# Batch 0 enters its feed-forward part during attention heads 30 and 31; the tail of a transformer block reordered

## The diff under test

- Chunks 0 to 3 are transposed during head 30 (chunk 0) and head 31 (chunks 1 to 3), and DVE then makes their shifted, scaled tokens and their mixes (`front`), reading the transposed tokens in PSUM directly. Each chunk keeps its mix in storage of its own, so that none waits for a product. What is left of these chunks in the tail is their three products, relu, square, sigmoid and the gate.
- For chunks 4 to 7 the copy of the transposed tokens from PSUM (`xT`) goes: ACT scales the shifted tokens from PSUM, DVE mixes from PSUM.
- The four output products of batch 1 stand in a row on PE. The row norms of its exponential map come from DVE's statistics and not from ACT's accumulations, and square roots in the tail come from steps on DVE (on POOL for the last norm of chunks 0 to 5) and not from ACT's Sqrt.
- The attention norm and its residual are one multiply-add on DVE (`fold`, x + v * scale); the row constant that this leaves out (`less`) is put into the bias of the last norm. ACT scales batch 1's rows into tokens and does the last norm's rows; DVE does all last adds, POOL none.
- In heads that share out a head's inverse or make a late root, the reciprocal is cut in eight pieces between the maxima.

The diff, cut to the new lines of its core; old lines but for the constants are left out:

```diff
-X1_POOL = 2
-OUT_POOL = 7
+HALF_B = 2 * CB
+OWN_RSTD = 6
...
-FIRST_TURN = 12
+TURNS = {(HEADS - 2, 12): 0, (HEADS - 1, 2): 1, (HEADS - 1, 7): 2, (HEADS - 1, 12): 3}
...
+        mixed = [vT, mixed_y[:, 0], mix_prev[:, 1], mixed_y[:, 1]] + [mixed_work[:, c % 2] for c in range(BC)]
+        squared = [square[:, 2:4, :], shares[3][:, 0:KT, :]]
...
+            def out_scale(first, n):
+                cols = slice(first * CB, (first + n) * CB)
...
+                pool.wait_ge(f_bn, first + n)
+                nc.gpsimd.tensor_tensor(a, even, odd, ALU.subtract)
...
+                for _ in range(ROOT_STEPS):
+                    link(nc.gpsimd.tensor_tensor(t, y, y, ALU.mult))
+                    link(nc.gpsimd.tensor_tensor(t, t, x, ALU.mult))
+                    link(nc.gpsimd.tensor_scalar(t, t, -0.5, 1.5, ALU.mult, ALU.add))
+                    link(nc.gpsimd.tensor_tensor(y, y, t, ALU.mult))
+                link(nc.gpsimd.tensor_tensor(t, mean, y, ALU.mult))
+                nc.gpsimd.tensor_tensor(bias, less, t, ALU.subtract).then_inc(f_scale_pool, 1)
+            out_scale(0, BC)
+            out_scale(BC, 2)
...
+            def scaled_rows(dst, src, c, done):
+                for j in range(CB):
+                    blk = c * CB + j
+                    last = nc.scalar.activation(dst(j), src[:, blk, :], ACT.Identity, scale=sc["rstd"][:, blk:blk + 1],
+                                                bias=sc["bias"][:, blk:blk + 1])
+                last.then_inc(done, 1)
+            def to_tokens(c):
+                act.wait_ge(e_rstd, c // 2 - 1)
+                act.wait_ge(f_tr, c - 1)
+                scaled_rows(lambda j: token[:, c % 2, j, :], x_sb, c, f_token)
+            def previous(c):
                 act.wait_ge(f_tr, c + 1)
                 after(act, f_mix, 2 * (c - 1))
...
+                if c + 1 < CHUNKS:
+                    nc.scalar.activation(edge[:, c % 2, :], ps[:, 4:6, CT - 1:CT].rearrange("p k o -> p (k o)"),
+                                         ACT.Copy).then_inc(f_edge, 1)
+                for w in (1, 0):
                     for k in range(KT):
...
+                        last = nc.scalar.activation(mix_prev[:, c % 2, w, k, 1:CT], ps[:, 4 + k, 0:CT - 1], ACT.Copy,
                                                     scale=omu_sb[:, w, k:k + 1])
                     last.then_inc(f_prev, 1)
...
+            def relu(c):
                 after(act, f_sq, c * KT)
                 for dt in range(KT):
                     act.wait_ge(f_k, c * KT + dt + 1)
                     nc.scalar.activation(square[:, dt, :], ps[:, 2 + dt, :], ACT.Relu).then_inc(f_relu, 1)
...
+            def squares(c):
+                if c == 1:
+                    act.wait_ge(s_att, QC * HEADS // KH)
+                after(act, f_kv, (c - 1) * 2)
                 for dt in range(KT):
                     act.wait_ge(f_relu, c * KT + dt + 1)
...
+                    nc.scalar.activation(squared[c % 2][:, dt, :], square[:, dt, :], ACT.Square).then_inc(f_sq, 1)
             def gate(c):
                 act.wait_ge(f_r, c + 1)
                 after(act, f_o, c - 1)
                 nc.scalar.activation(vT[:, c % 2, :, :], ps[:, 0:2, :], ACT.Sigmoid).then_inc(f_sig, 1)
+            def finish(c):
+                if c < OWN_RSTD:
+                    act.wait_ge(f_scale_pool, c // BC + 1)
+                else:
+                    act.wait_ge(f_scale, c - OWN_RSTD + 1)
+                scaled_rows(lambda j: y_sb[:, c * CB + j, :], y_sb, c, f_norm)
+            nc.scalar.activation(first_exp[:, :], zero_col[:, 0:1], ACT.Sigmoid)
             act.wait_ge(s_omu, 1)
             act.wait_ge(s_pv, HEADS * KB)
...
+            relu(0)
+            squares(0)
             gate(0)
...
+            for c in range(BC, CHUNKS):
+                out(c)
+            for c in (1, 2, 3):
+                relu(c)
+                squares(c)
+                if c < 3:
                     gate(c)
...
+            to_tokens(4)
+            gate(3)
+            previous(4)
+            to_tokens(5)
+            relu(4)
+            squares(4)
+            previous(5)
+            gate(4)
+            finish(0)
+            finish(1)
+            relu(5)
+            squares(5)
+            to_tokens(6)
+            previous(6)
+            gate(5)
+            finish(2)
+            finish(3)
+            relu(6)
+            squares(6)
+            to_tokens(7)
+            previous(7)
+            gate(6)
+            finish(4)
+            relu(7)
+            squares(7)
+            finish(5)
+            gate(7)
+            finish(6)
+            finish(7)
...
+                even, odd, m2_even, m2_odd = (statistic(n, b, KB) for n in (1, 4, 2, 5))
+                dve.wait_ge(e_bn0, (b + 1) * BC)
...
+                link(nc.vector.scalar_tensor_tensor(s["arg"], s["m2"], 1.0 + EPS, s["a"], ALU.add, ALU.add))
+                root_of(s["arg"], s["inv"], s["tmp"])
+                link(nc.vector.tensor_tensor(s["y0"], s["arg"], s["inv"], ALU.mult))
...
+                link(nc.vector.tensor_scalar(s["arg"], s["var"], 1.0 / D, LN_EPS, ALU.mult, ALU.add))
                 link(nc.vector.scalar_tensor_tensor(s["mean"], s["w"], 1.0 / D, s["z"], ALU.mult, ALU.add))
                 link(nc.vector.tensor_tensor(s["shift"], s["mean"], s["d"], ALU.mult))
...
+                root_of(s["arg"], s["rstd"], s["tmp"])
                 link(nc.vector.tensor_tensor(s["scale"], s["rstd"], s["f"], ALU.mult))
+                link(nc.vector.scalar_tensor_tensor(s["less"], s["shift"], -1.0, s["scale"], ALU.mult, ALU.mult))
...
+            def fold(c):
+                for j in range(CB):
+                    blk = c * CB + j
+                    last = nc.vector.scalar_tensor_tensor(x_sb[:, blk, :], v_sb[:, blk, :], sc["scale"][:, blk:blk + 1],
+                                                          x_sb[:, blk, :], ALU.mult, ALU.add)
+                last.then_inc(e_x1, 1)
+                dve.wait_ge(e_x1, c + 1)
                 layer_stats(x_sb, e_bn1, c)
...
+            def own_rstd(b, n, done, count):
+                s = {k: small(k, b, n) for k in sc}
                 dve.wait_ge(done, count)
...
+                link(combine_stats(b, n))
                 link(nc.vector.tensor_scalar(s["arg"], s["var"], LN_EPS, None, ALU.add))
                 root_of(s["arg"], s["rstd"], s["tmp"])
+            def token_scale(b):
+                s = {k: small(k, b, HALF_B) for k in sc}
+                own_rstd(b, HALF_B, e_bn1, 2 * b + 2)
+                nc.vector.scalar_tensor_tensor(s["bias"], s["mean"], -1.0, s["rstd"], ALU.mult, ALU.mult
+                                               ).then_inc(e_rstd, 1)
...
+            def first_column(c):
+                before = zero_col[:, :] if c % BC == 0 else edge[:, (c - 1) % 2, :]
+                return nc.vector.tensor_tensor(previous_of(c)[:, :, :, 0], omu_sb[:, :, :],
+                                               before.unsqueeze(1).broadcast_to([P, 2, KT]), ALU.mult)
+            def previous_of(c):
+                return mix_prev[:, 0 if c < BC else c % 2]
+            def mix_way(c, w):
+                for k in range(KT):
+                    last = nc.vector.scalar_tensor_tensor(mixed[c][:, w, k, :], ps[:, 4 + k, :], mu_sb[:, w, k:k + 1],
+                                                          previous_of(c)[:, w, k, :], ALU.mult, ALU.add)
+                last.then_inc(f_mix, 1)
+            def front(c):
+                dve.wait_ge(f_tr, c + 1)
+                after(dve, f_mix, 2 * c)
+                for w in (1, 0):
+                    for k in range(KT):
+                        nc.vector.tensor_scalar(previous_of(c)[:, w, k, 1:CT], ps[:, 4 + k, 0:CT - 1],
+                                                omu_sb[:, w, k:k + 1], None, ALU.mult)
+                link(first_column(c))
+                if c + 1 < BC:
+                    link(nc.vector.tensor_copy(edge[:, c % 2, :], ps[:, 4:6, CT - 1:CT].rearrange("p k o -> p (k o)")))
+                for w in (1, 0):
+                    mix_way(c, w)
...
+                if step in (5, 6):
+                    for c in (2 * step - 10, 2 * step - 9):
+                        fold(c)
                 if step == 7:
...
+                    own_rstd(0, KB, e_bn1, BC)
                     to_tokens(0)
                     to_tokens(1)
+                if step == 8:
+                    front(0)
+                    to_tokens(2)
...
+            def invert(g, part=0, parts=1):
+                cols = slice(part * CT // parts, (part + 1) * CT // parts)
+                if part == 0:
+                    dve.wait_ge(s_oT, g + 1)
+                    after(dve, s_shares, 16 * QC * g)
+                ins = nc.vector.reciprocal(inverse[:, cols], oT[:, cols])
+                if part + 1 == parts:
+                    ins.then_inc(s_inverse, 1)
...
+                sharing = g > KH and (g - 1) % KH == 0
```

(234 more changed lines are left out.)

113 lines of the change are left out of this document (4 added, 109 removed).

## The computation

```python
x = x + layernorm(attention(layernorm(x)))     # 2 x 2048 x 256
x = x + layernorm(ffn(layernorm(x)))

def layernorm(x):
    return (x - mean(x)) / sqrt(var(x) + 1e-5)

def attention(x):
    v = log_map(mu, x)
    q, k = (clip(heads(v @ w.T)[..., 1:], -5, 5) for w in (Wq, Wk))     # with a 0th coordinate put in front
    sc = (-q0 * k0 + q @ k.T) / sqrt(16)
    out = softmax(sc) @ heads(v @ Wv.T)
    return project(exp_map(mu, out @ Wo.T))     # sinh by row norm, clip to 8, 0th coordinate put back

def ffn(x):
    x_prev = shift_by_one_token(x)
    xr, xk = (mu * x + (1 - mu) * x_prev for mu in (mu_r, mu_k))
    return sigmoid(xr @ W_r.T) * (square(relu(xk @ W_k.T)) @ W_v.T)
```

## Where the time went without the edit

| what | before |
|---|---|
| device time, median of 3 runs (lowest to highest) | 1306.72 us (1303.91 to 1309.47) |
| the profiled execution's own time | 1309.78 us |
| its span in the trace | 1308.0 us |
| PE busy | 1170.8 us (90%) |
| ACT busy | 1114.2 us (85%) |
| DVE busy | 764.7 us (58%) |
| POOL busy | 117.8 us (9%) |
| the exponentials alone (ACT, 1024 of them) | 970.2 us, 1022 ns each |

### Profiler output for the unedited kernel

One profiled execution on the slowest core, in us unless ns is written; L12 is line 12 of the kernel. 1 busy time (PEld: TensorE's weight loads), 2 busy tenths in 40 slices (PEclk: granted clock), 3 DMA queues, 4 the chain that ended last, 5 costly groups with the idle time before them and its releaser, 6 DMA issues. The chain is left out here.

```text
span 1308.0 us, 20321 instructions
## 1 busy us (share of the span) xinstructions
PE 1170.8 (90%) x7696; PEld 353.7 (27%) x7696; DVE 764.7 (58%) x1244; ACT 1114.2 (85%) x1334; POOL 117.8 (9%) x114
## 2 busy tenths in 40 slices
PE   0786899999999999999999999999999999986894
PEld 0442222222222222222222222222212222154563
DVE  5574454466445655574445555576676566237987
ACT  2473799999999999999999999999989999965572
POOL 3232000001000100000000000000003000000113
PEclk9997899999999999999999999999999999988998
DMA  5132011111111111111111111111111110000003
GB/s 187 34 89 84 28 36 41 41 41 42 41 40 41 42 41 40 41 35 34 36 40 37 37 31 33 32 38 39 38 35 33 33 33 10 13 9 0 1 25 105
DMA packets 40861, 53.44 MB, mean 41 GB/s; under 512 B 9217, under 2 KB 28793, under 8 KB 40763
## 3 DMA queue, kind: packets, MB, share of 16 engines
q1 hardware_dynamic: 40467, 51.87, 14.1%
q10 hardware_dynamic: 296, 0.27, 0.1%
HBM read 31.00 MB, written 12.58 MB: 33 GB/s over the span
## 5 line engine op out<-in xcount | busy, mean ns | idle before, releaser
L608 ACT ACTIVATE work<-ps 128x1024 f32<-128x1024 f32 x1024 | 970.2, 1022 | 58.4 <-PE ps L1447 56.9
L1460 PE MATMUL ps<-work,v_head 128*32 128x512 f32 x4096 | 547.5, 607 | 0.4 <-ACT work L608 0.4
L1447 PE MATMUL ps<-q_three,k_three 64*128 64x512 f16 x2048 | 397.2, 388 | 33.2 <-ACT work L608 21.3
L897 DVE TENSOR_REDUCE group_max<-ps 128x2 f32<-128x1024 f32 x256 | 313.2, 1226 | 192.1 <-PE ps L1323 192.1
L1447 PEld LDWEIGHTS ps<-q_three,k_three 64*128 64x128 f16 x2048 | 98.1, 93 | 629.3 <-ACT work L608 533.0
L1460 PEld LDWEIGHTS ps<-work,v_head 128*32 128x32 f32 x4096 | 80.7, 108 | 120.2 <-issue 110.2
L1323 PE MATMUL ps<-group_sums,q_three 48*128 48x512 f16 x512 | 99.8, 387 | 13.6 <-DVE group_max L897 8.3
L1116 DVE RECIPROCAL inverse<-oT 128x512 f32<-128x512 f32 x32 | 107.1, 3347 | 0.1
L409 POOL TENSOR_TENSOR v_head<-v_sb,one_col 128x256 f32<-128x256 f32 x32 | 19.6, 613 | 547.2 <-PE ps L1460 547.2
L1110 DVE COPY oT<-ps 128x512 f32<-128x512 f32 x32 | 22.0, 689 | 79.6 <-PE ps L1460 79.6
L1263 PE MATMUL ps<-ident_sb,token 128*128 128x128 f32 x104 | 15.5, 298 | 50.4 <-DVE token L818 38.5
(11 more groups left out here) (176 smaller groups left out, 780.1 us busy)
## 6 DMA issues: line engine op xcount, KB each, us to landing
k_three<-k_parts SPq DMA_DIRECT2D x62, 128.0 KB
q_three<-q_parts SPq DMA_DIRECT2D x62, 128.0 KB
x_sb<-in_x SPq DMA_DIRECT2D x8, 512.0 KB, 8.1
y_sb<-oT SPq DMA_DIRECT2D x128, 32.0 KB, 2.5
out<-y_sb SPq DMA_DIRECT2D x8, 512.0 KB, 2.9
k_three<-k_parts SPq DMA_DIRECT2D x62, 64.0 KB
q_parts<-parts SPq DMA_DIRECT2D x16, 240.0 KB, 2.9
k_parts<-parts SPq DMA_DIRECT2D x16, 240.0 KB, 4.8
```

The lines of the kernel that those rows point to most:

```text
L608: nc.scalar.activation(probs[:, (g * KB + kb) % PROBS, :].rearrange("p (f a q) -> p f a q", f=2, a=2)[:, :, half, :], ps[:, half * 2:half ...
L897: nc.vector.tensor_reduce(group_max[:, g % 2, :, pair], ps[:, bank:bank + 2, :], AX_X, ALU.max).then_inc(s_gmax, 1)
L1447: last = nc.tensor.matmul(ps[:, half * 2 + n, :], kT[g % 3][rows, kb * P:(kb + 1) * P], qT[g % 3][rows, half * CT:(half + 1) * CT], start= ...
L1460: last = nc.tensor.matmul(ps[c * VW:(c + 1) * VW, 6 + g % 2, :], v_head[:, g % 2, kb, :], probs[:, (g * KB + kb) % PROBS, c * CT:(c + 1) * ...
```

## Forecast, written ahead of the run

Heads bound by ACT's exponentials, only the tail from about 1151 us changes: first tokens 1213, chunk 4's mix 1220, three rounds (38 us) plus 12 for POOL to 1270, then 24: span 1294. Predicted 1293 us, range 1280 to 1304.

## On the chip

| what | before | after |
|---|---|---|
| device time, median of 20 runs (lowest to highest) | 1306.9 us (1303.91 to 1309.68) | 1310.86 us (1308.1 to 1313.37) |
| the profiled execution's own time, its span | 1309.78 us, 1308.0 us | 1308.49 us, 1306.7 us |
| PE, ACT, DVE, POOL busy | 1170.8, 1114.2, 764.7, 117.8 us | 1161.8, 1097.0, 773.6, 97.7 us |

The account below looks back on a forecast made before the run.

Parts of the forecast that it names:

- The entry of batch 0 into the idle DVE of head 31 costs the heads nothing.: Head 31, DVE idle for 20 us: entry of chunks 0 to 3 there is free and takes 16 of the tail's 32 mixes.
- DVE gets free, and batch 1's first rows come to tokens after 62 us instead of 84.9.: Tail, from about 1151 us: batch 1 stays serial (product, exponential map, norm, fold, scaling), its first tokens near 1213 us.
- From there to chunk 4's product k 7 us.: Tail, after batch 1's first tokens near 1213 us: chunk 4's mix at 1220 us, from which a loop sets the pace.
- Three rounds of 12.7 us, and 12 us for POOL's hold-up: 50 us from chunk 4's k to chunk 7's.: Tail loop: product k 3.70 us, relu and square 2.4, the rest about 6.6; with POOL's wait, chunk 7 mixed near 1270.
- POOL's hold-up: ACT's list in the tail: last norm of chunks 0 and 1, ahead of chunk 5's relu, waits some 12 us for POOL.
- 24 us from chunk 7's k to the end.: End of the tail: k, relu, square, kv, gate, norm, add and store of chunk 7 need 24 us, a span of 1294.
- The prediction's strongest way to a slower kernel: Tail: POOL's some twenty steps take 1.5 us each, ACT waits 30 us, gaps slow the clock: 1316 us; slower had chance 0.07.
- POOL's adds stretched DVE's mixes and rows: Tail of the kernel before: POOL's adds of 2457 ns were believed to stretch DVE's 872 and 661 ns; they go.

## Looking back

### Why the prediction was wrong

The forecast was 1293 us, with a range of 1280 to 1304; the changed kernel took 1310.86, and the outcome within 0.5% of the kernel before had been given a chance of 0.13.

The main cause of the measured outcome: in ACT's list the last norm's rows of chunks 0 and 1 stand ahead of chunk 5's relu, and they wait for POOL's root. ACT idles 15.5 us there and spends 4.0 us on the rows, while chunk 5's product has been done since 1238.2 us. With these rows moved behind the next gate, and nothing else but the later rows shifted in turn, the kernel took 1294.36 us against 1306.48 of the kernel before (ratio 0.9909, 0.9883 to 0.9935); with POOL's chain made 3.5 us longer it took 1315.47. So the wait gives back the change's gain. The prediction had seen this wait and had counted 12 us for it, so it is the main cause of the loss but not of the miss: the miss is the sum of four terms, below.

The prediction's steps, point by point, in us from the end of the last exponential:

- *The entry of batch 0 into the idle DVE of head 31 costs the heads nothing.* Right: DVE is busy for 14.34 us of a window of 20 that was empty, and the heads take 1013.6 us, before 1015.7.
- *DVE gets free, and batch 1's first rows come to tokens after 62 us instead of 84.9.* Right in kind: 65.3. By the traces the 19.6 us have two halves. The exponential map starts 9.5 us earlier (at 26.2 and not 35.7), with the output products in a row and the row norms taken from DVE's statistics; and the stretch from the end of its norm to the first token row is 10.4 us instead of 20.8, with the residual folded in; before, it also held a mix that took 4.81 us beside an add on POOL. This split was read from the traces and not tested by a run.
- *From there to chunk 4's product k 7 us.* Measured 12.4. ACT's four rows take 2.08 us where DVE's took 1.38, the transposes 1.97 us at a granted clock of 0.50 where they took 1.10 before, and DVE's list has chunk 3's gate ahead of chunk 4's mix: it idled 6.6 us for kv of chunk 3, which PE's list has behind chunk 4's transposes.
- *Three rounds of 12.7 us, and 12 us for POOL's hold-up: 50 us from chunk 4's k to chunk 7's.* This is the step that failed most: 59.2. It has two terms. The hold-up was put at 12 us, as the length of POOL's chain; chunk 5's relu started at 1251.84 us and, going by the 2.0 us by which it follows the start of its product where nothing holds it, could have started at 1236.6: 15.3 us. The three rounds were put at 38 us and took the other 43.9. In the last, 16.8 us from k to k, the product with relu and square took 5.2 us where 6.1 were counted, but rows, transposes, scaling and mix took 9.3 where 6.6 were counted, and k began 2.4 us after its mix. For these 2.4 us the prediction had no term: in PE's list r and kv of the chunk before stand between the transposes and k. With r put ahead of the transposes alone the kernel took 1307.51 us, 3.4 less.
- *24 us from chunk 7's k to the end.* Right: 24.2.

The errors before the last step add up: 3.3 us up to the first token row, 5.4 up to chunk 4's k, 5.9 in the rounds and 3.3 in the hold-up make 18 us, the forecast tail of 143 us against 161.1. All have the same sign, the forecast gain was 14 us, and so the sign of the gain went too. The prediction's strongest way to a slower kernel was right in kind, ACT standing behind POOL, but at the wrong price: it asked for steps of 1.5 us on POOL, and the measured steps of 0.30 us (6.5 us for the 23 of the chain) were enough, since 9.0 of the 15.5 us are the wait until POOL may begin (ACT is free at 1232.35 us, POOL starts at 1241.32). POOL needs the statistics of four chunks, and DVE makes these behind chunk 5's mix and chunk 4's gate.

PE's clock is not the cause. From 1210 to 1270 us it was granted at 0.75 to 0.82 of full speed on average, partly at 1.2 and partly at 2.4 GHz, with gaps of up to 17.8 us in PE's work, and a product r took up to 4.94 us and not 3.62. But what the products and transposes after gaps took beyond their 3.62 and 1.04 us adds up to 6.7 us, and in the tail of the kernel before to 8.3: the clock cost the changed kernel no more.

On lists that hold: the Trainium skill, TensorE: Matmul & The Clock Gate, section "Architectural detail: the array is 16× 32×32, not 1× 128×128", says that the queues of ScalarE and VectorE are strictly in order and that TensorE only pulls weight loads ahead. The trace agrees: r, ready at 1233.9 us, ran at 1257.71 behind transposes that were not.

On ACT's rows: the Trainium skill, ScalarE: Activation LUTs, section "What ACT_TABLE_LOAD costs", gives an operation with a bias per partition about 280 ns and 0.833 ns for each element of a row, and about 93 ns for each further operand of that kind; an estimate from it for 256 elements with scale and bias is 586 ns. The trace agrees: 589 and 597 ns.

### What to carry to other kernels

Before moving late work to an idle engine, look at what stands behind it in that engine's list: an operation that waits holds everything after it, and its price is the wait until its last input exists, not the length of the chain that makes it. Put work that nothing needs soon (here the last norm of finished chunks) behind the work that starts the next round, on each engine; on PE, put a product whose input is there ahead of transposes that still wait. And compare two profiles stage by stage from a common event: the spans alone had the sign wrong here.

### What the runs showed of the hardware

POOL's smallest operations get longer beside DVE's large adds. In the changed kernel (POOL's timeline, then DVE's):

```profile
1241.32 0.23 POOL L449 TENSOR_TENSOR sc_a<-stats 128x16 f32<-128x16 f32 x1 [156.49 <-DVE stats L758]
...
1268.63 1.11 POOL L449 TENSOR_TENSOR sc_a<-stats 128x8 f32<-128x8 f32 x1 [20.77 <-DVE stats L758]
1269.71 1.18 POOL L450 TENSOR_TENSOR sc_w<-stats 128x8 f32<-128x8 f32 x1
```

```profile
1268.47 2.35 DVE L1266 TENSOR_TENSOR y_sb<-y_sb,x_sb 128x1024 f32<-128x1024 f32 x2
```

The same operation, on half of the columns, takes 1.11 us and not 0.23, and two of them end with the two adds. The Trainium skill, SBUF — State Buffer, section "Who interferes with whom", says that a VectorE instruction with two inputs in SBUF contends with a GpSimd instruction that reads SBUF, and that what they share is locked exclusively. The trace agrees for POOL's side; DVE's two adds were not longer for it (2.35 us here, 2.34 at 1285.27 us, where POOL was idle).

The other direction shows in the kernel before, where POOL's add began first. DVE's last eight rows of the last norm (shortest, median and longest ns), then POOL's add beside one of them:

```profile
L1039 DVE TENSOR_SCALAR y_sb<-y_sb,sc_mean,sc_rstd x8: 400/408/2448, 1298.4 to 1302.9; 128x256 f32<-128x256 f32 x8
```

```profile
1299.89 2.34 POOL L448 TENSOR_TENSOR y_sb<-y_sb,x_sb 128x1024 f32<-128x1024 f32 x1 [2.54 <-DVE y_sb L1039]
```

The row that started at 1299.93 us, beside the add, took 2448 ns, the median row 408. Four mixes that started at 1274.29 us, beside an add of 2.78 us on POOL, took 4.82 us, and four at 1255.61, with POOL idle, 2.74. So the prediction was right to believe that POOL's adds stretched DVE's mixes and rows (means of 872 and 661 ns before). No run tested this alone, and the changed kernel's shorter mixes (744 ns) differ in that they read the tokens from PSUM.
